# Ten extra full-precision products ahead of the first scores, stores of the last maxima on one queue, and two chunks' tails taken in turn

### What does this kernel compute?

```python
def attn(x, Wq, bq, Wk, bk, Wv, bv, Wo, bo, attn_scale):
    q, k, v = (... x @ W.T + b, as B, T, 16, 8 ...)
    scores = jnp.einsum('bqhd,bkhd->bhqk', q, k) * attn_scale[0]
    scores = jnp.where(mask[None, None], -jnp.inf, scores)
    out = jnp.einsum('bhqk,bkhd->bqhd', softmax(scores), v).reshape(B, T, C)
    return out @ Wo.T + bo

def ffn(x, ...):
    scores = sigmoid(xf @ gate_weight.T)
    # the best 4 of 8 groups of experts by scores + bias, of these the best 6 experts,
    # weights scores / sum * 2.5, zero for all others: combine
    for each expert: routed += combine[:, e] * (silu(g) * u @ dn.T)
    return routed + silu(xf @ shared_gate_w.T) * (xf @ shared_up_w.T) @ shared_down_w.T

x = layernorm(x + attn(x))
x = layernorm(x + ffn(x))
```

### Which lines change?

Once the V projections are issued, PE makes HOLD = 10 products of wq with the first 512 columns of xT into the bank for values; nobody reads them. In the last group, whose maxima are stored in two halves, SyncE issues all twelve stores of a half where ScalarE issued six of them. The steps of the tails of chunks 0 and 1 are merged, chunk 1 lagging by 4.5 steps, where chunk 0's came first and chunk 1's behind them. For this att, attT and ex have two buffers each (the second att and attT lie in yy).

```diff
+HOLD = 10
 def max_steps():
-    tail = [(kind, 0, i) for kind, i in CHUNK_STEPS]
...
-            if tail and (g, n) >= TAIL_FROM and n % 2:
-                steps.append(tail.pop(0))
     steps.append(("top", len(TOPS) - 1, 0))
-    return steps + tail + [(kind, 1, i) for kind, i in CHUNK_STEPS[:ROUTED]]
+    tails = [(k, 0, step) for k, step in enumerate(CHUNK_STEPS)]
+    tails += [(k + CHUNK_LAG, 1, step) for k, step in enumerate(CHUNK_STEPS[:ROUTED])]
+    return steps + [(kind, n, i) for _, n, (kind, i) in sorted(tails)]
...
-TAIL_FROM = (NG, 0)
+CHUNK_LAG = 4.5
...
                 split_done[g] = end + hop
-                if TOPS[g][1] is not None:
-                    todo["act"].append(("rows", g, 0, end + hop, 2000))
...
-        att, attT = (sb(n, [P, QUAD * C], f32) for n in ("att", "attT"))
+        att, attT = ([sb(n, [P, QUAD * C], f32)[:, :], yy[:, at, :, :].rearrange("p t c -> p (t c)")]
+                     for at, n in enumerate(("att", "attT")))
...
                 else:
-                    store_half(sp, t, 0)
+                    for f in range(2):
+                        store_half(sp, t, f)
...
-            def store_tops(t):
-                act.wait_ge(max_split, t + 1)
-                store_half(act, t, 1)
...
-                    if n:
-                        act.wait_ge(comb_ready, n)
-                    act.activation(ex, src[:, 0:QUAD * E], ACT.Exp, scale=-1.0).then_inc(logits_exped, 1)
+                    if n >= 2:
+                        act.wait_ge(comb_ready, n - 1)
+                    act.activation(ex[n % 2], src[:, 0:QUAD * E], ACT.Exp, scale=-1.0).then_inc(logits_exped, 1)
...
-                if i == 0 and t:
-                    dve.wait_ge(out_by_channel, n)
+                if i == 0 and n >= 2:
+                    dve.wait_ge(out_by_channel, n - 1)
...
             pe.wait_ge(masks_loaded, 32)
+            pe.wait_ge(v_ready, 1)
+            for _ in range(HOLD):
+                pe.matmul(bank(VALUES), wq[:, :], xT[:, 0:BANK], start=True, stop=True)
```

More of the change, by code:

```diff
@@ L376, in build @@
         combT = sb("combT", [E, 2, BANK], f32)
-        work = sb("work", [P, 1024], f32)
+        work = sb("work", [P, 1152], f32)
         yy = sb("yy", [P, 2, QUAD, C], f32)
@@ L416, in piece_of @@
             return work[:, at[0] - n:at[0]]
-        sc, sfc, comb, ex = (piece_of(QUAD * E) for _ in range(4))
+        sc, sfc, comb, *ex = (piece_of(QUAD * E) for _ in range(5))
         comb3 = comb.rearrange("p (t e) -> p t e", e=E)
@@ L904, in tail_step @@
                     act.wait_ge(out_by_channel, n + 1)
-                    act.copy(attT[:, :], src).then_inc(attT_copied, 1)
+                    act.copy(attT[n % 2], src).then_inc(attT_copied, 1)
                 elif kind == "x1T":
@@ L938, in _ @@
                     copy_tops(g)
-                elif kind == "rows":
-                    store_tops(g)
                 else:
@@ L1019, in output @@
                 dve.wait_ge(sums_inverted, t + 1)
-                if i == 0 and t:
-                    dve.wait_ge(out_by_channel, n)
+                if i == 0 and n >= 2:
+                    dve.wait_ge(out_by_channel, n - 1)
                 if t == 0:
                     dve.wait_ge(v_ready, NC)
-                dve.tensor_tensor(att[:, i * C:(i + 1) * C].rearrange("p (h d) -> p h d", d=D), o[:, :, 0:D],
+                dve.tensor_tensor(att[n % 2][:, i * C:(i + 1) * C].rearrange("p (h d) -> p h d", d=D), o[:, :, 0:D],
                                   rec[:, t % 2, :].unsqueeze(2).to_broadcast([P, HEADS, D]),
@@ L1075, in router @@
                         dve.wait_ge(router_steps, steps_before(2) + 2)
-                    dve.tensor_scalar(ex, ex, 1.0, None, ALU.add).then_inc(router_steps, 1)
+                    dve.tensor_scalar(ex[b % 2], ex[b % 2], 1.0, None, ALU.add).then_inc(router_steps, 1)
                     dve.wait_ge(router_steps, steps_before(1) + 1)
-                    dve.reciprocal(sc, ex).then_inc(router_steps, 1)
+                    dve.reciprocal(sc, ex[b % 2]).then_inc(router_steps, 1)
                     steps_before(1)
@@ L1277, in tail_step @@
                     for t in range(QUAD):
-                        mm = pe.transpose(dst[:, t * P:(t + 1) * P], att[:, t * C:(t + 1) * C], ident[:, :])
+                        mm = pe.transpose(dst[:, t * P:(t + 1) * P], att[n % 2][:, t * C:(t + 1) * C], ident[:, :])
                     mm.then_inc(out_by_channel, 1)
@@ L1283, in tail_step @@
                     for t in range(QUAD):
-                        mm = pe.matmul(dst[:, t * P:(t + 1) * P], attT[:, t * P:(t + 1) * P], wo[:, :],
+                        mm = pe.matmul(dst[:, t * P:(t + 1) * P], attT[n % 2][:, t * P:(t + 1) * P], wo[:, :],
                                        start=True, stop=True)
```

### Where does the old version spend its time?

One profiled execution on the slowest core, in us unless ns is written; L12 is line 12 of the kernel. 1 busy time (PEld: TensorE's weight loads), 2 busy tenths in 40 slices (PEclk: granted clock), 3 DMA queues, 4 the chain that ended last, 5 costly groups with the idle time before them and its releaser, 6 DMA issues.

```text
span 480.8 us, 7765 instructions
## 1 busy us (share of the span) xinstructions
PE 438.0 (91%) x2665; PEld 210.1 (44%) x2665; DVE 352.1 (73%) x848; ACT 225.4 (47%) x302; POOL 141.6 (29%) x244
## 2 busy tenths in 40 slices
PE   5669999999999999999986988899999999999992
PEld 2422222323333332323232334567676676666660
DVE  2659978888988888797981464686768869855863
ACT  4520036576757767667635775523332342322220
POOL 4064412856656362514433425000000000000000
PEclk9955558999999999999999599899999999999997
DMA  3565126120101011000000004023333333442330
GB/s 120 181 207 159 33 69 205 29 86 3 49 29 42 29 35 35 3 1 1 3 2 3 0 9 87 28 106 100 104 81 102 106 89 103 133 142 89 115 104 22
DMA packets 27382, 34.22 MB, mean 71 GB/s; under 512 B 6096, under 2 KB 16464, under 8 KB 27344
## 3 DMA queue, kind: packets, MB, share of 16 engines
q1 hardware_dynamic: 26192, 33.00, 23.2%
q10 hardware_dynamic: 1152, 0.74, 0.6%
HBM read 29.07 MB, written 4.46 MB: 70 GB/s over the span
## 4 chain that ended last, share of the span: by engine, by line
PE 75%; DVE 12%; issue 5%; ACT 3%; POOL 2%; ACTq 2%; DMA 1%; DVEq 0%; SPq 0%; POOLq 0%
PE ps L1342 13%; PE ps L1259 13%; PE ps L1384 12%; DVE mx L987 9%; PE ps L1357 6%; PE ps L1359 6%; PE ps L1358 6%; PE ps L1255 6%; PE ps L1325 5%; PE ps L1221 2%; ACTq L571 2%; ACT probs L884 1%; PE ps L1272 1%; DVE x L1052 1%; DMA wq<-in_wqT 1%
## 5 line engine op out<-in xcount | busy, mean ns | idle before, releaser
L987 DVE TENSOR_REDUCE mx<-ps 128x2 f32<-128x256 f32 (+3 forms) x384 | 190.0, 552 | 37.5 <-PE ps L1259 36.0
L884 ACT ACTIVATE probs<-ps 128x1024 f32<-128x1024 f32 (+2 forms) x160 | 143.0, 940 | 73.0 <-PE ps L1325 66.4
L1259 PE MATMUL ps<-rows_k,rows_q 48*128 48x128 bf16 (+3 forms) x576 | 115.0, 304 | 5.1 <-DVE mx L987 3.0
L1342 PE MATMUL ps<-probs,Vg 128*32 128x512 f32 (+3 forms) x768 | 85.3, 518 | 1.5 <-POOL probs L758 1.4
L927 ACT ACTIVATE rows_q<-ps 128x512 f32<-128x512 f32 x68 | 40.5, 597 | 95.0 <-PE ps L1359 92.3
L1357 PE MATMUL ps<-x1hi,w_hi 128*128 128x512 f32 x136 | 74.6, 548 | 2.2 <-ACT work L913 2.2
L1259 PEld LDWEIGHTS ps<-rows_k,rows_q 48*128 48x128 bf16 x576 | 35.5, 97 | 90.9 <-DVE mx L987 67.4
L754 POOL TENSOR_SCALAR_AFFINE_SELECT probs<-probs 64x512 f32<-64x512 f32 x64 | 42.3, 662 | 111.2 <-ACT probs L884 109.8
L1325 PE MATMUL ps<-rows_q,rows_k 51*128 51x512 bf16 (+3 forms) x384 | 69.1, 343 | 3.0 <-ACT probs L884 2.9
L1384 PE MATMUL ps<-rows_k,w_down 128*128 128x512 f32 x136 | 69.7, 595 | 0.7 <-DVE rows_k L1203 0.7
L1198 DVE TENSOR_TENSOR rows_q<-ps,rows_q 128x512 f32<-128x512 f32 x64 | 44.1, 689 | 34.9 <-PE ps L1384 34.6
(11 more groups left out here) (105 smaller groups left out, 328.0 us busy)
## 6 DMA issues: line engine op xcount, KB each, us to landing
comb_rows<-weights SPq DMA_DIRECT2D x128, 128.0 KB, 2.9
scratch<-oT SPq DMA_DIRECT2D x8, 384.0 KB, 2.6
w_raw<-in_unitT SPq DMA_DIRECT2D x17, 128.0 KB, 2.4
rows_q<-scratch SPq DMA_DIRECT2D x16, 96.0 KB
rows_k<-scratch SPq DMA_DIRECT2D x14, 96.0 KB
w_down<-in_unitT SPq DMA_DIRECT2D x1, 1088.0 KB, 6.7
xT<-in_xT SPq DMA_DIRECT2D x4, 256.0 KB, 5.7
rows_q<-scratch SPq DMA_DIRECT2D x16, 64.0 KB
```

Source lines behind the costliest of these rows:

```text
L884: act.activation(dst, src, ACT.Exp).then_inc(exps_ready, 1)
L987: dve.tensor_reduce(to, src, AX.X, ALU.max).then_inc(max_read, 1)
L1259: mm = pe.matmul(dst[:, at * m:(at + 1) * m], rows_q[f:f + ROWS, s, p + qt * P:p + (qt + 1) * P], rows_k[f:f + ROWS, s, p + k0:p + k0 + m] ...
L1342: mm = pe.matmul(ps[STRIP * j:STRIP * (j + 1), VALUES * BANK:VALUES * BANK + m], Vg[:, g % 2, kt, j, :], probs[:, (NB * g + b) % SLOTS, j, ...
```

### How long did it take before?

| | before |
|---|---|
| median of 3 runs | 483.38 us |
| profiled execution | 482.52 us, span 480.8 us |
| PE busy | 438.0 us (91%) |
| VectorE (DVE) busy | 352.1 us (73%) |
| ScalarE (ACT) busy | 225.4 us (47%) |
| GpSimd (POOL) busy | 141.6 us (29%) |
| mean granted clock of PE | 0.924 |
| chain that ended last, by engine | PE 75%, DVE 12%, issue 5%, ACT 3% |

### Faster or slower?

New time over old: 0.9686, so faster.

The changed kernel takes 467.91 us (median of 4 runs, 467.32 to 469.39) against 483.51 us (482.3 to 483.87): a ratio of 0.9686, 95% interval 0.9657 to 0.9716. The profiled span fell from 480.8 to 465.8 us, by 15.0 us.

The account below looks back on a forecast made before the run. VectorE was taken to limit the gain from a faster PE in the score stage, with PE setting the pace after it. Early part 5, ScalarE's block 5 and second chunk's tail 4 sum to 14 us: 469 us, range 460 to 480.

Parts of the forecast that it names:

- the early part: Up to 78 us: about 3 plus 4 us of VectorE's idling removed, less the products' overrun, about 5 us gained.
- ScalarE's block: Last group: six stores hold ScalarE 4.33 us, attT copied late; 3 us PE idling plus 2 us half-speed work counted.
- SyncE's stores are off the path: Last group: SyncE's twelve stores come later, but the exponentials needing them start about ten us after the maxima are split.
- The second chunk's tail: Second chunk's normalization, 1.02 and 2.49 us of chain, with the turns around it, should lie under attention work: about 4 us.
- The overrun of the products: Ahead of the first scores: ten products should take 9 to 12 us and overrun PE's idle gap by 1 to 3 us.
- The clock stays up afterwards: After the ten products, PE's clock was expected to stay up, where it had stood at 0.50 from 24 to beyond 72 us.
- the 3 us of VectorE's idling: Score stage ahead of 36 us: about 3 us of VectorE's idling removed, one part of the early gain.

### Why was the prediction right, and which of its steps failed?

The prediction was 469 us: 5 us less by ten filler products that keep PE busy ahead of the first scores, 5 us less by taking stores off ScalarE at the last group, and 4 us less by taking the second chunk's tail in turn with the first's. The kernel took 467.91 us, 15.6 us less than before. That the total came out so near is in part luck: the early part gave 2 to 4 us less than forecast, the tail 2.6 us more, and nearly half of the stores' gain came from an order of work that the prediction had not counted. Two of its steps failed outright.

**The main cause is the end of attention.** From the split of the last group's first maxima to the first product of w_down, with which the expert loop is under way, the kernel took 63.3 us before and 52.1 us after: 11.2 of the 15.0 us by which the profiled span fell. With six of twelve stores put back on ScalarE this stretch took 57.4 us; with the tails one after the other again it took 58.7 us. That is 5.3 us for the stores and 6.6 us for the tails, 11.9 together where both at once gave 11.2. With the ten products taken out it stayed at 52.1 us. A second execution of the changed kernel took 50.5 us, so these sizes hold to some 1.6 us.

- **ScalarE's block: predicted 5 us, measured 5.3.** With six stores of each half back on ScalarE it issued for 4.58 and 4.36 us, exponentials and the copy of attT waited for that, and PE stood for 3.44 us ahead of the projection that needs the copy. Part of the gain is another thing: with SyncE issuing all twelve, but every engine's instructions in the order planned around ScalarE's stores, the stretch took 54.5 us. The block alone is thus worth about 2.9 us of the stretch (4.0 us of the medians, 476.03 against 471.99), and the order that the planner makes without the stores the other 2.4. The nearness of 5.3 to 5 is luck to that extent.
- **"SyncE's stores are off the path": failed.** They are on the chain that ended last. I looked only at who reads the stored rows. But the split of the second half's maxima writes the same buffer mh that the first half's twelve stores read, so GpSimd waited 4.48 us for their landing, the mask queued behind the split came late, and PE waited 2.33 us for it. The gain is net of this wait. Most of it only took the place of another: the second split came 11.4 us after the first, and 10.7 us before the change, when ScalarE copied those maxima late. The Trainium skill, "DMA: Bandwidth & Descriptors", section "Issuing engines are not separate DMA queues", says that issuing from several engines saves only the issuing time. The traces agree: two queues issued a half's twelve stores in 4.58 us, one took 6.8 us (244.24 to 251.03 us), and it was cheaper to spend SyncE's time than ScalarE's.
- **The second chunk's tail: predicted 4 us, measured 6.6.** I counted the normalization and the turns around it. Apart again, the tails also leave PE idle as the expert loop starts: from 296 to 308 us it was busy for 9.36 us of 12 at a mean clock of 0.72, where the change has 12.00 at 1.00. PE was busy for only 1.95 us of the 4 from 296 to 300 us, then the clock stood at 0.50 from about 300 to 307 us, and products of the expert loop that take 0.23 us on the chain took 0.43 us. ScalarE also loaded a table three times there, 1.28 us each, where the change has one load. Behind the first product of w_down this cost 2.0 us more (174.2 us to the end, against 172.2).
- **The overrun of the products: predicted 1 to 3 us, measured 0.3.** I took ten products from the first eight, 10.08 us for eight with their waits. The ten took 8.59 us, 0.86 each, at a granted clock of 1.00, and ended at 27.92 us where the scores had begun at 27.64 before (28.53 with the products taken out). With the products but the tails one after the other, PE even stood for another 0.59 us behind them until the rows had arrived.
- **"The clock stays up afterwards": failed.** It stayed at 1.00 to nearly 32 us and then fell to 0.50 in the middle of the score stage, though PE counts as busy for 2.00 us of 2 from 32 to 34 us and again from 34 to 36 us. So it did in all five executions with the products, by 32 us each time. Here VectorE sets the pace, with 11.62 us of 12 from 36 to 48 us. Of the 3 us of VectorE's idling that the products should have removed ahead of 36 us, they removed 0.9 (VectorE busy for 7.43 us from 24 to 36 us, 6.57 before). The clock rose again at about 69 us in this execution, 76 before. The early gain was therefore not 5 us but 3.2 in the profiles, and 471.0 - 467.91 = 3.1 us by the medians, or 471.0 - 469.63 = 1.4 us with the change's second measurement. The intervals of the ratios overlap (0.9707 to 0.9827 without the products; 0.9657 to 0.9716 and 0.9622 to 0.9749 with them), so a gain of 1.4 to 3.1 us is the best that can be said. Some of it, 0.6 to 2.4 us, is seen directly: the first group's maxima are split at 54.58 to 55.53 us in five traces with the products, and at 56.11 and 57.00 us in two without.

What stays open is why the clock fell in the score stage while PE was busy, and what sets the moment at which it rises again.

### What carries over to other kernels?

When DMA issues move off a compute engine, ask two things: what its in-order queue held back meanwhile, and who overwrites the buffer that the slower queue now reads for longer; a second buffer for mh is the next thing to try here, and was not tried. Merge two dependent chains of small steps before shaving either: PE's idle time at the seam of two stages can be paid again in the stage that follows, as with the tails apart, where some 7 us at half clock came behind it. A dense filler ahead of a stage that another engine paces kept the clock for the first 4 us of the stage at most here, so count on what it shows and not on the whole stage.

### What was not expected of the hardware?

- One and the same kernel had its clock rise at about 69 us in one execution (granted clock 0.68 for 68 to 70 us, then 1.00) and at about 76 us in another (0.57 for 74 to 76 us, then 1.00). The Trainium skill, "TensorE: Matmul & The Clock Gate", section "What's actually happening", calls the rise run-variable and gives its moment 500 ns either way. The traces agree that it varies, but here it moves by some 6 us, far more than that.
- The clock can fall without PE idling for long: from 229 to 236 us in the change's second profile, with PE busy for 1.54 us and then 2.00 us of each 2. The first mark came 246.22 - 243.31 = 2.9 us later than in the kernel with the older order of stores, whose clock had risen at nearly the same time. The kernel with the tails apart had such a drop too, from about 229 to 232 us; the other five traces had none there.
- It can also stay up where it fell before: behind the same wait of PE for a mask, 2.33 and 2.30 us long, the clock stood at 0.50 for 258 to 260 us in the change's first profile and at 1.00 throughout in its second. With this, the drop above and the two moments of the rise, the two profiles of one kernel lie 4.7 us apart at the first mark and 3.1 us apart at the end.
- ScalarE reloads its table whenever Exp and Silu alternate, 1.28 us each time. Before, two such loads stood on the chain into the expert loop, at 300.29 and 303.17 us, because chunk 1's routing came after the first Silu; with the merged tails that Exp comes earlier, and only one load, at 288.03 us, is left there.
